# Extra matrix products with constant operands on TensorE in the first five iterations of a software-pipelined layer

**Profile.** The page is one execution under the profiler, slowest core; times in us unless marked ns, Lnnn a source line. Parts: engine busy times, 40 slices in busy tenths (PEclk is TensorE's granted clock), DMA queues, the critical chain, the costliest instruction groups (busy, mean ns, idle before and its releaser), DMA issues.

```text
span 2290.9 us, 50769 instructions
## 1 busy us (share of the span) xinstructions
PE 2118.5 (92%) x13871; PEld 1773.2 (77%) x13871; DVE 1768.5 (77%) x4943; ACT 1516.3 (66%) x2844; POOL 1057.3 (46%) x1291
## 2 busy tenths in 40 slices
PE   0266999999999999999999999999999999999998
PEld 0144888888888888888888888888888888887876
DVE  7455788887888878888788777888778888787774
ACT  4365767667676676766767667676676766766552
POOL 6664454444544445444454444544445444453331
PEclk9966999999999999999999999999999999999999
DMA  5201121222212222112221222211222112221211
GB/s 171 63 15 39 59 68 38 63 67 67 66 37 64 67 67 67 38 62 67 67 66 37 63 67 67 67 38 62 67 67 67 37 63 67 67 67 31 70 40 34
DMA packets 79029, 136.91 MB, mean 60 GB/s; under 512 B 10560, under 2 KB 52288, under 8 KB 78976
## 3 DMA queue, kind: packets, MB, share of 16 engines
q1 hardware_dynamic: 77536, 130.45, 18.7%
q10 hardware_dynamic: 1440, 5.83, 0.7%
HBM read 59.51 MB, written 76.74 MB: 59 GB/s over the span
## 4 chain that ended last, share of the span: by engine, by line
PE 52%; issue 22%; POOL 8%; DVE 8%; ACT 5%; POOLq 1%; DVEq 0%; ACTq 0%
PE bank L1396 21%; POOL CB L784 5%; PE bank L1502 3%; PE bank L1492 3%; PE bank L1457 3%; PE bank L1552 3%; PE bank L1468 2%; PE bank L1580 2%; PE bank L1599 2%; POOL XD L728 1%; DVE W L1090 1%; PE bank L1510 1%; PE bank L1568 1%; PE bank L1528 1%; PE bank L1558 1%
## 5 line engine op out<-in xcount | busy, mean ns | idle before, releaser
L1396 PE MATMUL bank<-w_hi,XHI 128*128 128x512 f32 (+1 forms) x1560 | 602.3, 386 | 1.4 <-DVE XLO L1279 1.4
L1396 PE MATMUL bank<-w_hi,XLO 128*128 128x512 f32 (+1 forms) x1560 | 554.0, 355 | 0.0
L1396 PE MATMUL bank<-w_lo,XHI 128*128 128x512 f32 (+1 forms) x1560 | 552.7, 354 | 0.0
L1031 DVE SCALAR_TENSOR_TENSOR CX<-bank,cw,CX 128x252 f32<-128x252 f32 (+5 forms) x804 | 352.7, 462 | 66.3 <-ACT CX L827 66.1
L1396 PEld LDWEIGHTS bank<-w_hi,XLO 128*128 128x128 f32 x1560 | 295.2, 189 | 46.3
L1396 PEld LDWEIGHTS bank<-w_lo,XHI 128*128 128x128 f32 x1560 | 295.7, 190 | 44.4
L1396 PEld LDWEIGHTS bank<-w_hi,XHI 128*128 128x128 f32 x1560 | 295.6, 189 | 41.0 <-DVE XLO L1279 1.6
L812 ACT ACTIVATE T<-bank 64x512 f32<-64x512 f32 x256 | 151.4, 592 | 254.3 <-PE bank L1492 249.6
L784 POOL TENSOR_TENSOR CB<-CB,CM 48x252 f32<-48x252 f32 (+5 forms) x402 | 263.1, 654 | 72.6 <-ACT CM L812 24.4
L741 POOL TENSOR_TENSOR RS<-VE,half_neg 128x1 f32<-128x1 f32 x65 | 35.5, 546 | 480.7 <-DVE VE L1223 480.7
L1492 PE MATMUL bank<-VB,W 128*128 128x256 f32 x512 | 143.9, 405 | 91.4 <-DVE W L1096 89.4
(11 more groups left out here) (257 smaller groups left out, 5189.7 us busy)
## 6 DMA issues: line engine op xcount, KB each, us to landing
carried<-T SPq DMA_DIRECT2D x65, 512.0 KB, 4.5
T<-carried SPq DMA_DIRECT2D x65, 512.0 KB, 3.8
out<-HB SPq DMA_DIRECT2D x129, 256.0 KB, 3.1
XTC<-in_x SPq DMA_DIRECT2D x64, 128.0 KB, 3.5
w_raw<-in_w_all ACTq DMA_DIRECT2D x8, 584.0 KB, 11.4
tables<-tab SPq DMA_DIRECT2D x8, 560.0 KB, 3.9
TB<-tables SPq DMA_DIRECT2D x64, 70.0 KB, 2.8
carried<-U SPq DMA_DIRECT2D x65, 64.0 KB, 3.5
```

The source lines that it names most:

```text
L1031: inc(STT(CX[:, c, :, s:CS], src[:, :, 0:CS - s], cw[:, c, k:k + 1], CX[:, c, :, s:CS], ALU.mult, ALU.add), "conv")
L1396: ins = mm(bank[:, 0:c1 - c0], xs_[:, 1 - p, k, :], ws[:, k, c0:c1], start=(c0 == HID and k == 0 and n == 0), stop=(last == k and n == 2))
```

**Starting point.**

- median of 3 executions: 2296.11 us (2288.2 to 2297.39)
- profiled execution: 2292.67 us
- span of the profiled execution: 2290.9 us
- TensorE (PE) busy: 2118.5 us (92%)
- VectorE busy: 1768.5 us (77%)
- ScalarE busy: 1516.3 us (66%)
- GpSimd busy: 1057.3 us (46%)

**Task.**

```python
h = _s4d_kernel(log_dt, x, B, inv_A_real, A_imag, 1024)        # 64 steps x 128 rows x 1024
h = concatenate([cls_tok, h], axis=1)
h = h + attn(layernorm(h))       # down to 128, gelu, two hydra passes, up to 1024
h = h + ffn(layernorm(h))

def ffn(x):
    base_out = einsum('btd,od->bto', x, base_W) + base_b       # 1024 -> 1024
    w = routing_weights(x @ router_W.T + router_b)             # 8 experts
    t = einsum('btd,erd->bter', x, A)
    return base_out + einsum('bter,eor->bto', t * w, B) * 2.0
```

**Change tried.** In iterations 0 to 4 each call of `bases` now issues three 128x512 products per step k that it stands for, with the row selector as the stationary operand and half of the up-projection's bias rows as the moving one. Both are constants that were loaded in the setup. That is 48 products an iteration, 240 in all. Each begins and ends its own accumulation, nothing reads the result, and no wait or semaphore is added. The first real use of each bank, in iteration 5, starts a new accumulation.

```diff
@@ def bases(h, a, b), in the TensorE stream @@
                                 wait(pe, te - 1, fin=h + 1)
                                 mm(bO[h][:, :], row_sel[:, :], base_bias[:, HALF * h:HALF * (h + 1)], start=True, stop=False)
                             ffn(HALF * h, HALF * (h + 1), bO[h], range(a, b))
+                        elif i < TILES:
+                            for k in range(3 * (b - a)):
+                                mm(bO[h][:, :], row_sel[:, :], up_bias[:, 0:HALF], start=True, stop=True)
```

**After the run.** Change in run time: -0.39%.

The changed kernel takes 2286.03 us (median of 20 executions, 2280.96 to 2290.43), the kernel before 2294.99 us (20 executions, 2288.2 to 2300.66). The ratio is 0.9961, with a 95% interval of 0.9952 to 0.997: faster by 9 us, or 0.4%.

A forecast was written before the change was run, and what follows sets the result against it. Took TensorE's slow-clocked pieces on the chain of waits in iterations 0 to 4 as the bound: 19 to 20 us won, less 7 us of delays, iterations 0 and 1 near nothing, about 13 us gained: 2283 us, range 2274 to 2293.

The forecast's parts named there:

- The clock rises from iteration 1 or 2 on: Iterations 0 to 4: 48 products an iteration, 11 us, keep TensorE at the higher clock level from iteration 1 or 2.
- The higher level is worth 19 to 20 us in iterations 2 to 4: TensorE's 17 us on the chain shrinks by about 7 us in the third iteration, about 6 each in fourth, fifth.
- Three groups of six delay the path by 2.3 us an iteration, 7 us in all: Behind the transposes of y, behind the out projection, ahead of the down projection: each delays the path 0.7 to 0.9 us.
- Iterations 0 and 1 gain nearly as much as they lose, since nine slow products stand ahead of the very first stage: Each gains about 3 us and loses nearly as much; nine products at the lower level precede the very first stage.
- From iteration 5 on nothing changes: From iteration 5 to the end TensorE is full, so the time there stays unchanged.
- The way to the other side: In the gaps the clock falls; products 0.43 us apart push the path about 4 us an iteration; 2312 us, chance 0.05.

**Why the prediction was right, and where its terms were off.**

The kernel became 9 us faster (2294.99 to 2286.03 us, ratio 0.9961, interval 0.9952 to 0.997). The prediction had 13 us: its mechanism was right, its sum too large. A gain of over 0.5%, which it held likeliest (0.52), did not come; 0.39% falls among the changes within 0.5% (0.43). Main cause: in iterations 0 to 4 TensorE waits for other engines again and again and ran at the lower of its two clock levels (1.2 GHz) much of the time, while its work was on the chain of waits; the added products keep it busy enough for the higher one (2.4 GHz). The mean granted clock between 120 and 225 us went from 0.62, 0.74 and 0.65 (three stretches of 35 us) to 0.90, 0.95 and 1.00, and the down projection from 3.78 to 1.95 us. With the same 240 products but 8 columns wide instead of 512, the clock stayed at 0.60 to 0.71, the down projection at 3.76 us, and the kernel took 2296.71 us, as long as before (ratio 1.0006, interval 0.9995 to 1.0017). The Trainium skill ("TensorE: Matmul & The Clock Gate", section "What's actually happening") tells of a gate that sets the array's clock by how busy it has been recently, at 1.2 GHz when idle and 2.4 GHz when busy. By that rule the trace agrees: 3.78 and 1.95 us for the same sixteen products are nearly two to one.

Point by point:

- *The clock rises from iteration 1 or 2 on.* It held, and the rise came even earlier: the nine products ahead of the first stage had raised the clock by 89.50 us, where that stage took 1.13 us instead of 2.07.
- *The higher level is worth 19 to 20 us in iterations 2 to 4.* The mechanism was right, the size too large: the net gain of these three iterations (the third to the fifth) was 7.5 us, and with the delays counted below, 8.1 us, the clock gave about 15.6. The sum took every slow piece of TensorE on the chain of waits of before as won. The chain of waits is the work that ended last, followed back from the end; what lies beside it can take its place when it gets shorter. So it was here: behind the down projection another chain runs, over VectorE's products, GpSimd's skip product and ScalarE's squares. In the fourth iteration the piece of the chain from the stage behind the down projection to the squares took 10.60 us before and 9.99 us after, though the mix and the first token products in it had become 1.2 us shorter (1.45 and 2.07 to 1.15 and 1.13); in the fifth, 10.59 and 10.01 us. The chain of the changed kernel shows what holds it:

```profile
168.70 3.26 issue
171.98 1.05 POOL XD L728
```

  And the out projection stayed slow in part: it stands on the chain with 1.18 us in the third iteration and 1.58 us in the fourth, against 0.86 us in the fifth.

- *Three groups of six delay the path by 2.3 us an iteration, 7 us in all.* The sum was a little small, and one place of the nine was wrong. On the chain of the changed kernel's third iteration they stand with

```profile
147.75 2.56 PE bank L1422 x6
...
151.48 1.38 PE bank L1422 x6
...
161.15 1.38 PE bank L1422 x6
```

  where the kernel before waited 0.67, 0.46 and 0.67 us for ScalarE's copies and a product of VectorE: a delay of 3.5 us. In the fourth iteration it is 3.2 us. In the fifth it is 1.4 us, of the first two groups alone, as the third is not on the chain: it fills a wait for ScalarE ahead of the transposes of T, 1.93 us long before, of which 0.43 us is left. Together 8.1 us. The lines of that wait, before and after:

```profile
235.14 1.09 PE L1457 MATMUL bank<-ident,T 128*128 128x128 f32 x4 [1.93 <-ACT T L873]
```

```profile
225.91 0.63 PE L1460 MATMUL bank<-ident,T 128*128 128x128 f32 x4 [0.43 <-issue]
```

  The first group was mis-sized: it comes after 2.40 us (3.37 us in the fourth iteration) of waiting for ScalarE, which also splits weights there. The clock had fallen, and its products stand some 0.43 us apart. In the fifth iteration, where ScalarE has no weights left to split, the wait is 0.38 us and the group takes 1.39 us.
- *Iterations 0 and 1 gain nearly as much as they lose, since nine slow products stand ahead of the very first stage.* The term that was put near nothing gave 2.1 us, and its reason failed. The nine products start at 85.58 us, while VectorE still works on the setup, and the first stage starts 0.60 us after the start of VectorE's last sum, in both kernels. The loss came later: from iteration 0's transposes of H to its down projection it took 4.62 us instead of 3.60. With the added products left out of both iterations, the stretch of iterations 0 to 4 became 3.2 us longer in the profiled execution (the kernel's 2286.27 us is not to be told from 2286.03).
- *From iteration 5 on nothing changes.* It held: 2045.1 us before and 2045.4 us after from iteration 5's mix to the end.
- *The way to the other side: the clock falls in the gaps all the same, and products 0.43 us apart push the path, to 2312 us.* It came about in some places only: behind the long wait ahead of the transposes of y in the third and fourth iterations, and ahead of iteration 1's down projection, where six products take 2.56 us of the chain. Its sum adds four times 4 us; five iterations would give 2316 us. The side itself is near, though by another way: with twice as many products the clock stood at 1.00 between 120 and 190 us, the products were 0.23 us apart, and the kernel took 2312.59 us (ratio 1.0072). That the two numbers are alike is chance.

So the predicted gain of 13 us came out as 9 to 10 because the gross gain was about 4 us too large in the sum and the delays 1 us too small, against about 2 us more from iterations 0 and 1. That it landed 3 us from the measured time is in part luck, since these errors partly cancel.

Still open: whether another placing gives more. With six products moved ahead of the transposes of y the kernel took 2280.06 us (four executions, ratio 0.9931, 0.9911 to 0.995), but the profiled execution shows only 0.4 us of that in iterations 0 to 4. With those six and two other groups left out, behind the out projection and ahead of the down projection, the kernel took 2283.42 us (ratio 0.9956, 0.9939 to 0.9973), which is not to be told from the changed kernel's time. In the profiled execution iterations 0 and 1 took 2.9 us longer and iterations 2 to 4 1.4 us less, so these groups may be worth leaving out in iterations 2 to 4 alone; that was not run.

**What to carry to other kernels.**

Where a pipeline fills and TensorE's work lies on the path, look at the granted clock by stretch, and compare the duration of one operation there with the same operation in the full part: a factor of two (3.78 and 1.95 us here) is the most that filler products can win back of it. Filler costs its own time (0.23 us for 512 columns) wherever it is longer than the wait that it stands in, so count both; here 48 products an iteration in five iterations won 9 us and 96 lost 18. And before the slow pieces are summed up, look for the chain beside them: what it bounds is not won.

**What the runs showed of the hardware.**

The added products stood 0.23 us apart at the higher level (twelve in 2.76 us). The Trainium skill ("TensorE: Matmul & The Clock Gate", section "Wait — 56ns, not 53.3ns?") gives 215.7 ns from start to start for back-to-back products of 512 columns at that level; the measurement of 230 ns decides here.

The busy time of TensorE in the profile did not tell its clock here: between 120 and 155 us, it was busy for 27.80 us at a clock of 0.60 with added products of 8 columns, and for 28.58 us at 0.90 with 512 columns.

Executions of one kernel spread over 7 to 12 us (kernels with eight executions or more), and the profiled ones differ by as much where all kernels have the same instructions. From iteration 5's mix to the end they took 2044 to 2052 us: 2045.1 us in the kernel before, 2052.3 us in the one without added products in iterations 0 and 1. Of these 7.2 us, 5.9 arise behind 2020 us. The last iterations, where the pipeline empties, first of the kernel before and then of that one:

```profile
2220.00:2290.00 70.00, 60.59 (x332) 48.76 (x330) 33.72 (x104) 22.29 (x50) 11.88 (x14) 0.97 0.11 28
```

```profile
2220.00:2290.00 70.00, 61.80 (x322) 49.70 (x321) 33.57 (x103) 20.47 (x44) 11.27 (x14) 0.93 0.09 24
```

The granted clock differs there as well, 0.97 and 0.93, in the same part of the program. That the clock makes the spread was not tried.
